# Macaron block (MoE, attention, MoE) on eight cores: down product by token, routing weight applied in the residual update

## The chip, the cores and the metric

One Trainium2 chip (trn2), eight cores, one program. The 16 sequences are shared out two to a core, the weights go to every core, and no core talks to another. The metric is the device time of the slowest core, in microseconds (us). TensorE is written PE below, VectorE DVE, ScalarE ACT, GpSimd POOL, as the profile has them.

## The reference

For each sequence of 256 tokens of 128 features: `x = x + 0.5*ffn(ln(x))`, `x = x + attn(ln(x))`, `x = x + 0.5*ffn(ln(x))`. The feed-forward is a mixture of eight routed experts and a shared one, each `(silu(x @ w_gate) * (x @ w_up)) @ w_down` with 256 hidden features:

```python
scores = jax.nn.softmax(x @ gate_w, axis=-1)
topk_w, topk_idx = jax.lax.top_k(scores, 2)
topk_w = topk_w / (jnp.sum(topk_w, axis=-1, keepdims=True) + 1e-20)
onehot = jax.nn.one_hot(topk_idx, E, dtype=x.dtype)
w_per_expert = jnp.einsum('nke,nk->ne', onehot, topk_w)
for e in range(E):
    hid = jax.nn.silu(x @ w_gate[e]) * (x @ w_up[e])
    y = y + w_per_expert[:, e:e + 1] * (hid @ w_down[e])
shared = jax.nn.silu(x @ ws_gate) * (x @ ws_up) @ ws_down
```

Both kernels compute all experts for all tokens. The attention has 16 heads of 8 features, each split in two halves of 4 with a causal softmax of its own, combined with a lambda per head.

## The kernel before

A core holds its two sequences (b = 0, 1) in `x_sb`, token-major: 128 partitions (tokens) by two blocks j of 128 features. There are four feed-forward runs f = 0 to 3 (run f works on b = f % 2; runs 0 and 1 ahead of the attention, 2 and 3 behind it), and in each nine experts, counted c = 9f + n. `ORDERS` gives the experts' order: the shared one first, in run 3 last.

**Steps of a run.** `stats`, `moments` (DVE), `power` (POOL, lines 670 and 671) and `normed` (DVE, 899) make the layer norm; `turn_x` (PE, 1217) turns it feature-major, `x_hi` and `x_lo` (740, 905) split it into a high and a low fp32r part. `gate` makes logits (PE) and then the routing weights `w_tok`, by some 16 small DVE steps from `gate_max` to `weights`; one of them, `below_one` (950), is a tensor-scalar operation from SBUF to SBUF. For each expert, `gate_proj` and `up_proj` make six matmuls each (lines 1209 to 1211: high by high, low by high, high by low; 256 tokens move over 128 weight columns). `silu` (ACT, 761 or 763) reads the gate product, `hidden` (DVE, 1011) multiplies it by the up product; in run 2 ACT makes tanh and a DVE step `silu_mul` (1002) more makes silu of it.

**Where the routing weight comes in.** `hid` is feature-major, so a weight of a token has to stand on every partition. `weights_hi` (DVE, a cast, 991) and `weights_lo` (995) split `w_tok`; `turn_w` (PE, 1236) turns them; `keep_w` (ACT, 748) keeps them; `spread` (PE, 1246, eight matmuls a run) copies each expert's row to all 128 partitions with the help of `pick`, a selection matrix that POOL makes at the start (`make_pick`, 607 to 610); `keep_spread` (ACT, 752) keeps that as `w_all`. `weigh_v` (DVE, 1020) multiplies `hid` (128 x 512) by it, for all 32 routed experts on DVE (`WEIGH_BY_VECTOR` names all of them). `down_proj` (PE, 1278) then makes two fp32 matmuls, `w_raw` standing and 256 tokens of `hid` moving, and the nine experts of a run are summed in one PSUM bank, `y_ps`. An fp32 matmul is two instructions in the trace. At the run's end come `y_out` (ACT, 768: factor 0.5, or 0.25 after tanh), `turn_y` (PE, 1286: back to token-major) and `add_y` (DVE, 1025: into `x_sb`).

**Order.** `plan()` writes out the order of steps on each engine before anything is built: a list scheduler with a duration for each part of a step (`PARTS`), expected times of arrival (`LOADED`, `CLEARED`), the longest way to the end as priority and a table of offsets (`AHEAD`, `PREFER`). Each engine then runs its list strictly in order and waits on semaphores. A step that uses a PSUM bank of the pool of five (`WORK_BANKS`) gets one by the plan.

**The start.** The SP queue issues x of sequence 0, the small inputs, the experts' weights one DMA each (384 KB), x of sequence 1 after the second of them and after waiting for x of sequence 0, the attention's weights last. ACT and DVE split each expert's gate and up weights (`split_hi` 728, `split_lo` 865). PE runs `WARM_UP` = 13 matmuls of 512 columns on the identity ahead of `turn_x`, and 2 behind it. `split_gate_lo` (DVE, 869) splits the router's weights; its input comes by the small DMA. When sequence 1 is normed, POOL clears `qs`, `ks`, `v1` and `kb` (624, 630 to 633, 638; four of these are 128 x 2048 memsets).

Of the kernel before, what the change touches and what calls it, by code (L numbers as in the profile page):

```python
# [19 lines left out]
F32 = mybir.dt.float32  # L20
# [7 lines left out]
P = 128  # L28
# [8 lines left out]
ORDERS = (RUNS - 1) * [ORDER] + [list(range(E)) + [E]]  # L37
# [21 lines left out]
SPLIT_BY_GPSIMD = ()  # L59
WEIGH_BY_VECTOR = (1, 2, 3, 4, 5, 6, 7, 8, 10, 11, 12, 13, 14, 15, 16, 17, 19, 20, 21, 22, 23, 24, 25, 26, 27, 28, 29, 30, 31, 32, 33, 34)  # L60
WORK_BANKS = 5
WARM_UP = (13, 2)
WARM_MATMUL = 0.215
PATIENCE = 0.09

AHEAD = (-105.6, -141.3, 2.6, 5.5, -2.2, 487.6)
NO_LEAD = (0,) * 6
PREFER = {
    "add_att": (0, 0, 3.4, 0.3, 0, 0), "add_y": (-8.7, -11.2, 0, 0, -8.8, 3.1), "all_odds": (-11.8, 28.3, 0, 0,
    13.5, 6), "balance": (-12.4, -4.4, 0, 0, -2.5, -31.4), "below_one": (2.5, 12.2, 0, 0, -1.6, -41),  # L70
    "best_two": (5, -4.3, 0, 0, 20.1, 7.1), "causal": (0, 0, 22.2, 0.7, 0, 0), "choose": (-7.1, -21.7, 0, 0,
    2.5, 2.9), "clear_k": (0, -0.5, 0, 0, 0, 0), "clear_q": (0, 9.1, 0, 0, 0, 0), "clear_v": (0, -10.8, 0, 0, 0,
    0), "combine": (0, 0, 1.7, 12.5, 0, 0), "compare": (-1.9, -2.8, 0, 0, -14.1, 4.5), "count": (7.5, -5.6, 0,
    0, -4.3, -11.3), "denominators": (0, 0, 18.6, -0.1, 0, 0), "down_proj": (-33.1, -3.3, 0, 0, -113.9, -13.5),
    "exp": (0, 0, -26, -18.7, 0, 0), "gate_max": (1.5, 2.1, 0, 0, -1.2, 0.7), "gate_proj": (0.4, 0.1, 0, 0,
    25.1, -10.6), "gate_tanh": (35, 3.1, 0, 0, -5.1, -24.1), "gated_v": (0, 0, 7.6, 5.3, 0, 0), "guess": (0, 0,
    -15.7, 15.9, 0, 0), "hidden": (0.2, -1.3, 0, 0, -48.4, 19.8), "inverse": (-6.5, -16.1, 0, 0, 0.1, 6.7),
    "invert_two": (7.9, -0.1, 0, 0, -5.6, -6.5), "keep_o": (0, 0, 2.6, -17.6, 0, 0), "keep_qkv": (0, 0, 3.6,
    -36, 0, 0), "keep_spread": (0.8, -45.4, 0, 0, -5.6, -4.1), "keep_w": (30.9, 0.4, 0, 0, -2.1, 5.7),
    "less_max": (-3.4, -1.6, 0, 0, -6.3, 0.2), "load_table": (-13.8, 0, 0, 0, 0, 0), "logits": (11.8, -11.4, 0,  # L80
    0, 16.9, -20.8), "lower": (-9.8, 33.7, 0, 0, 3, -8.2), "make_gain": (12.2, 0, 0, 0, 0, 0), "make_ident": (9,
    0, 0, 0, 0, 0), "make_lambda": (-5.4, 0, 0, 0, 0, 0), "make_mask": (37.1, 0, 0, 0, 0, 0), "make_pick":
    (-11.9, 0, 0, 0, 0, 0), "make_ranks": (-4.9, 0, 0, 0, 0, 0), "make_rotary": (-44.4, 0, 0, 0, 0, 0),
    "mean_sq": (0, 0, 3.7, -0.9, 0, 0), "mix": (0, 0, 0.3, -4.4, 0, 0), "moments": (-5.4, 7.7, 8.3, 2.8, 6.5,
    5.3), "newton": (0, 0, 3.8, 1.1, 0, 0), "normalise": (0, 0, -7.5, -10.4, 0, 0), "normed": (20.8, 27.4, 9.8,
    -1.2, -13.5, -6.5), "odds": (-1.9, -1, 0, 0, -3.5, 1.4), "out_proj": (0, 0, 9.6, -4.8, 0, 0), "place_k": (0,
    0, -8.2, -7.6, 0, 0), "place_q": (0, 0, 11.8, -1, 0, 0), "place_q2": (0, 0, -4.7, -21.9, 0, 0), "power":
    (8.4, 6.8, -24.5, 0.6, 14.7, 24), "project": (0, 0, 25.6, 2.1, 0, 0), "raise_two": (4.5, 1.8, 0, 0, 3.7,
    10.3), "rotate": (0, 0, 2.9, -0.7, 0, 0), "row_max": (0, 0, 5.2, -4.1, 0, 0), "scale_heads": (0, 0, 11.2,
    27.8, 0, 0), "score_max": (0, 0, -7.2, -76.9, 0, 0), "scores": (0, 0, -1.7, -5.4, 0, 0), "shift": (0, 0,  # L90
    15.7, 22.9, 0, 0), "shift_hi": (0, 0, -9.3, -1.3, 0, 0), "silu": (3.9, -3, 0, 0, 2, -2.4), "silu_mul": (0,
    0, 0, 0, 18.9, 0), "split_att_hi": (-1.3, 0, 0, 0, 0, 0), "split_att_lo": (0.8, 0, 0, 0, 0, 0),
    "split_gate_hi": (21, 0, 0, 0, 0, 0), "split_gate_lo": (5.4, 0, 0, 0, 0, 0), "split_hi": (21.1, 0, 0, 0, 0,
    0), "split_lo": (-616.4, 0, 0, 0, 0, 0), "spread": (45.2, 12.2, 0, 0, -2.1, 18.5), "stack": (0, 0, -0.4, 10,
    0, 0), "stack_hi": (0, 0, 16.6, -21, 0, 0), "stats": (1, -37.1, 0.4, -4, 8.8, 22.2), "sum_two": (-24.4,
    20.2, 0, 0, 0.8, -13.1), "times_lambda": (0, 0, 1.2, -34.6, 0, 0), "turn_k": (0, 0, -9, -6.2, 0, 0),
    "turn_o": (0, 0, -5, 5.1, 0, 0), "turn_q": (0, 0, -209, -1.8, 0, 0), "turn_q2": (0, 0, 0.9, -0.8, 0, 0),
    "turn_w": (2.8, 19.9, 0, 0, -48.6, 0.8), "turn_x": (-1.8, 10.9, -17.7, 24.3, 12.8, 24), "turn_y": (-19.5,
    -22.9, 0, 0, -6.7, -3), "turn_ya": (0, 0, -8.1, 12.8, 0, 0), "up_proj": (2.2, 2.9, 0, 0, 1.9, -0), "values":
    (0, 0, -62.3, -59.3, 0, 0), "warm_up": (0.9, 0, 0, 0, 0, 0), "weigh_v": (0.3, 8.4, 0, 0, 1.1, 6.3),  # L100
    "weights": (4.8, 1.7, 0, 0, -0.6, 4.4), "weights_hi": (10.2, -2.4, 0, 0, 2.6, 1.2), "weights_lo": (-7.5,
    16.7, 0, 0, -19.3, -21.8), "x_hi": (7.2, -50.3, 5.3, -7, -40.7, 6.5), "x_lo": (-28.2, -13.5, -1.8, -12.7,
    6.1, -9), "y_out": (-0.2, -5.8, 0, 0, -16, 5.6), "ya_hi": (0, 0, -5.6, 0.1, 0, 0), "ya_lo": (0, 0, -8.6, 1,
    0, 0),
# [38 lines left out]
LOADED = {"x": 5.0, "small": 4.7, "expert": 6.95, "next": 1.5, "att": 21.5}  # L143


def plan():
# [26 lines left out]
    step(G, "make_pick", at=0.8)  # L173
# [1271 lines left out]
```

## Time and profile before

| | us |
|---|---|
| median of 3 runs | 182.61 (181.3 to 182.62) |
| the profiled execution, device time | 182.19 |
| its span on the slowest core, core 2 | 180.5 |
| spans of the eight cores | 173.9, 175.0, 180.5, 175.0, 174.2, 175.2, 175.4, 174.9 |

| engine, core 2 | busy us | share |
|---|---|---|
| PE matmul | 168.5 | 93% |
| PE weight load | 135.1 | 75% |
| DVE | 132.7 | 74% |
| ACT | 89.9 | 50% |
| POOL | 52.3 | 29% |

The device time is the span of the slowest core and some 1.7 us around it. Matmuls overlap in the pipeline and the records show each from its issue to its end, so for PE the distance from start to start is the price, and busy time is no measure. The granted clock of PE has two levels here, 1.00 (2.4 GHz) and 0.50 (1.2 GHz).

### The profile page before, as it was taken

The page shows a single profiled execution, that of the slowest core. Times are in us where ns is not written, and L with a number is a line of the kernel's source. Part 1 is how long each engine was busy: PE and PEld are TensorE (multiplying, and loading weights), DVE is VectorE, ACT ScalarE, POOL GpSimd, SP SyncE. Part 2 cuts the span into 40 slices and gives each one's busy share as a digit, 9 for nine tenths or more (in the row PEclk, how much of TensorE's full clock was granted, in tenths as well). Part 3 has the DMA queues.
Part 4 walks back from the last instruction along what each step waited for, and adds up shares of the span by engine and source line. Part 5 has one row for each costly group of instructions (what it writes and reads, how often), then busy time and mean ns, then how long its engine had stood idle before and what let it go on. Part 6 is the DMA issues. An engine that isn't in the chain of part 4 may idle for free. (4 is left out here: it accounts for less than half of the span.)

```text
span 180.5 us, 3328 instructions; the slowest of 8 cores (173.9 to 180.5 us)
## 1 busy us (share of the span) xinstructions
PE 168.5 (93%) x1075; PEld 135.1 (75%) x1079; DVE 132.7 (74%) x396; ACT 89.9 (50%) x181; POOL 52.3 (29%) x123
## 2 busy tenths in 40 slices
PE   6879929999999999989999989999999999999992
PEld 5579928897899997566465555759778998999991
DVE  1377796695387989999971799976767898966640
ACT  3334617122642264789399458749944425272210
POOL 7424960000239100249456005724700020000000
PEclk9965995799999999999999999999999999999999
DMA  4997000000000000000000000000000000001001
GB/s 65 261 317 244 6 0 2 0 0 0 4 2 2 0 4 2 0 0 4 0 0 4 0 2 0 0 4 0 5 0 0 2 4 0 0 0 33 0 0 29
DMA packets 2688, 4.48 MB, mean 25 GB/s; under 512 B 368, under 2 KB 1520, under 8 KB 2672
## 3 DMA queue, kind: packets, MB, share of 16 engines
q1 hardware_dynamic: 2672, 4.27, 8.3%
q8 instruction: 9, 0.15, 0.3%
q14 instruction: 7, 0.06, 0.1%
HBM read 4.01 MB, written 0.26 MB: 24 GB/s over the span
## 5 line engine op out<-in xcount | busy, mean ns | idle before, releaser
L1209 PE MATMUL bank<-x_hi,w_hi 128*128 128x256 f32 x144 | 48.5, 336 | 0.0
L1211 PE MATMUL bank<-x_lo,w_hi 128*128 128x256 f32 x144 | 42.0, 292 | 0.0
L1210 PE MATMUL bank<-x_hi,w_lo 128*128 128x256 f32 x144 | 41.9, 291 | 0.0
L1278 PE MATMUL bank<-hid,w_raw 128*128 128x256 f32 x144 | 38.8, 399 | 0.0
L1011 DVE TENSOR_TENSOR hid<-act_g,bank 128x512 f32<-128x512 f32 x36 | 27.8, 772 | 13.2 <-PE bank L1211 10.8
L763 ACT ACTIVATE act_g<-bank 128x512 f32<-128x512 f32 x27 | 16.2, 599 | 33.2 <-PE bank L1211 33.2
L1209 PEld LDWEIGHTS bank<-x_hi,w_hi 128*128 128x128 f32 x144 | 28.9, 201 | 3.3 <-issue 1.4
L1111 DVE TENSOR_REDUCE mx<-bank 128x4 f32<-128x512 f32 x48 | 30.1, 681 | 1.7 <-PE bank L1338 1.5
L712 POOL TENSOR_SCALAR_AFFINE_SELECT probs<-probs 128x256 f32<-128x256 f32 (+1 forms) x48 | 22.6, 485 | 26.7 <-ACT probs L811 25.4
L1210 PEld LDWEIGHTS bank<-x_hi,w_lo 128*128 128x128 f32 x144 | 28.9, 201 | 0.7
L1278 PEld LDWEIGHTS bank<-hid,w_raw 128*128 128x128 f32 x144 | 26.5, 200 | 2.9
L1211 PEld LDWEIGHTS bank<-x_lo,w_hi 128*128 128x128 f32 x144 | 28.6, 199 | 0.0
L811 ACT ACTIVATE probs<-bank 128x512 f32<-128x512 f32 x48 | 25.8, 625 | 2.3 <-PE bank L1349 1.8
L1020 DVE TENSOR_TENSOR hid<-hid,w_all 128x512 f32<-128x512 f32 x32 | 21.8, 695 | 1.9 <-ACT w_all L752 1.4
L1338 PE MATMUL bank<-kb,q 128*128 128x512 f32 x48 | 22.2, 524 | 0.2 <-DVE mx L1111 0.2
L670 POOL TENSOR_SCALAR rstd<-mv 128x2 f32<-128x2 f32 x6 | 1.7, 289 | 57.5 <-DVE mv L889 57.5
L1349 PE MATMUL bank<-q,kb 128*128 128x512 f32 x32 | 11.6, 429 | 0.3 <-ACT probs L811 0.2
L752 ACT COPY w_all<-bank 128x512 f32<-128x512 f32 x16 | 8.7, 595 | 5.7 <-PE bank L1246 5.7
L1337 PE MATMUL bank<-mask_b,ident_b 128*128 128x512 bf16 x28 | 10.8, 386 | 0.5 <-DVE mx L1111 0.3
L1338 PEld LDWEIGHTS bank<-kb,q 128*128 128x128 f32 x48 | 9.3, 194 | 0.9 <-issue 0.5
L865 DVE TENSOR_TENSOR w_lo<-w_raw,w_hi 128x512 fp32r<-128x512 f32 x9 | 10.0, 1108 | 0.0
L819 ACT COPY o_sb<-bank 128x512 f32<-128x512 f32 x8 | 4.8, 605 | 8.6 <-PE bank L1368 8.6
(149 smaller groups left out, 253.8 us busy)
## 6 DMA issues: line engine op xcount, KB each, us to landing
w_raw<-in_experts_dram SPq DMA_DIRECT2D x9, 384.0 KB, 8.5
x_sb<-in_x_dram SPq DMA_DIRECT2D x2, 128.0 KB, 3.9
out_dram<-x_sb SPq DMA_DIRECT2D x2, 128.0 KB, 2.5
wa_raw<-in_att_w_dram SPq DMA_DIRECT2D x1, 176.0 KB, 10.2
small<-in_small_dram SPq DMA_DIRECT2D x1, 28.0 KB, 2.4
```

The source lines that it names most:

```text
L712: g.affine_select(out=v, in_=v, compare_op=ALU.is_ge, fill=0.0, base=0, pattern=pat, channel_multiplier=-1).then_inc(causal_done, 1)
L763: s.activation(act_g[:, c % 2, :], g_ps[:], ACT.Silu).then_inc(g_read, 1)
L811: read_bank(s.activation(probs[:, hp % 2, j, :], ps_of("mix", b, u)[:], ACT.Exp, scale=float(HALF) ** -0.5), "mix", b, u)
L1011: v.tensor_tensor(hid[:, c % 3, :], act_g[:, c % 2, :], u_ps[:], ALU.mult).then_inc(hid_done, 1)
L1020: v.tensor_tensor(hv, hv, wv, ALU.mult).then_inc(weighed_dve, 1)
L1111: read_bank(v.tensor_reduce(mx[:, b, c, half, rep, :], ps_of("scores", b, u)[:].rearrange("p (r k) -> p r k", r=KVH), AX.X, ALU.max), "sco ...
L1209: t_.matmul(o, a_hi, m_hi, start=start, stop=False)
L1210: t_.matmul(o, a_lo, m_hi, start=False, stop=False)
L1211: return t_.matmul(o, a_hi, m_lo, start=False, stop=stop)
L1278: ins = t_.matmul(y_ps[:, 0:SEQ], w_raw[:, e, 2, k], hid[:, c % 3, m], start=n == 0 and h == 0, stop=n == NE - 1 and h == 1)
L1338: t_.matmul(o, q1[:, half, rep, qt * P:(qt + 1) * P], kb[:, b, half, :, kt * P:(kt + 1) * P], start=not diagonal, stop=True).then_inc(unit ...
L1349: ins = t_.matmul(o[:], kb[:, b, half, j, 0:P], q2[:, half, i0:i0 + 2, :], start=True, stop=True)
```

## The change

- `down_proj` makes the product token-major: `hid` stands, `w_raw` moves. Four fp32 matmuls of 128 moving columns take the place of two of 256, into a bank of the pool, one bank an expert. It waits for `hidden` alone.
- `collect(c)` on DVE, two instructions an expert: `x_sb += share * y`, reading the product from PSUM; the share is the weight of the partition's token, which now has the 0.5 or 0.25 in it.
- `weights_hi`, `weights_lo`, `turn_w`, `keep_w`, `spread`, `keep_spread`, `weigh`, `y_out`, `turn_y`, `add_y` and `make_pick` are gone. `WORK_BANKS` is 6.
- The shared expert is first in run 3 too.
- The first expert's weights come in two pieces, the gate's part (128 KB) ahead of the small inputs, the rest behind them; each has its own split. x of sequence 1 is issued without a wait and has its own semaphore.
- `split_gate_lo` is placed behind `x_lo(0)`. Warm-up is 10 matmuls and 4, and `gate_proj(0)` waits for both.
- The last sequence is stored in two DMAs, one for each block of tokens, the first as soon as its block is collected.
- The tables `AHEAD`, `PREFER`, `PATIENCE` and `LOADED` have new values, so the order of steps changes throughout.

```diff
-ORDERS = (RUNS - 1) * [ORDER] + [list(range(E)) + [E]]
+ORDERS = RUNS * [ORDER]
...
-WARM_UP = (13, 2)
+PIECES = [(0, 0), (0, 1)] + [(n, None) for n in range(1, NE)]
+WORK_BANKS = 6
+WARM_UP = (10, 4)
...
-    step(V, "split_gate_lo", after=[("split_gate_hi",)])
+    step(V, "split_gate_lo", after=[("split_gate_hi",), ("x_lo", 0)])
...
+            step(T, "down_proj", c, after=[("hidden", c)])
+            step(V, "collect", c, after=[("down_proj", c), back("collect", 1), None if ORDERS[f][n] == E else ("weights", f)],
+                 frees_bank=("down_proj", c))
...
+            load_x(0)
+            sp.dma_start(w_raw[:, ORDER[0], 0:1], experts[ORDER[0]][:, 0:1]).then_inc(w_loaded[0], 16)
             sp.dma_start(small[:], small_in).then_inc(small_loaded, 16)
+            sp.dma_start(w_raw[:, ORDER[0], 1:3], experts[ORDER[0]][:, 1:3]).then_inc(w_loaded[1], 16)
+            for n in range(1, NE):
+                sp.dma_start(w_raw[:, ORDER[n]], experts[ORDER[n]]).then_inc(w_loaded[n + 1], 16)
                 if n == 1:
+                    load_x(1)
...
+            b = BATCH - 1
+            sp.wait_ge(tile_done, 1)
+            sp.dma_start(tiles[b][:, 0], x_sb[:, b, 0]).then_inc(x_stored, 16)
+            bank_used(sp, "down_proj", RUNS * NE - 1)
+            sp.dma_start(tiles[b][:, 1], x_sb[:, b, 1]).then_inc(x_stored, 16)
...
-                made["weights", f] = self_.mark(v.tensor_tensor(w_tok[:], chosen[:], by_token(rtop), ALU.mult))
+                made["weights", f] = self_.mark(v.scalar_tensor_tensor(out=w_tok[:, f], in0=chosen[:], scalar=step_scale(f),
+                                                                       in1=by_token(rtop), op0=ALU.mult, op1=ALU.mult))
...
+            def collect(c):
 
                 f, b, n, e = halves(c)
+                dve.wait_ge(down_done, c + 1)
+                if e != E:
+                    self_.after(made["weights", f])
+                if n:
+                    bank_used(dve, "down_proj", c - 1)
+                elif f >= BATCH:
+                    bank_used(dve, "out_proj", b)
+                y = ps_of("down_proj", c)
+                for j in range(SUB):
+                    share = step_scale(f) if e == E else w_tok[:, f, j, e:e + 1]
+                    ins = v.scalar_tensor_tensor(out=x_sb[:, b, j, :], in0=y[:, j * DIM:(j + 1) * DIM], scalar=share,
+                                                 in1=x_sb[:, b, j, :], op0=ALU.mult, op1=ALU.add)
+                    if c == RUNS * NE - 1 and j == 0:
+                        ins.then_inc(tile_done, 1)
+                read_bank(ins, "down_proj", c)
...
             def down_proj(c):
+
                 f, b, n, e = halves(c)
-                hidden_weighed(pe, c)
-                if n == 0 and f:
-                    pe.wait_ge(y_done, f)
-                for h in range(2):
-                    k, m = slice(h * P, (h + 1) * P), slice(h * SEQ, (h + 1) * SEQ)
-                    ins = t_.matmul(y_ps[:, 0:SEQ], w_raw[:, e, 2, k], hid[:, c % 3, m],
-                                    start=n == 0 and h == 0, stop=n == NE - 1 and h == 1)
+                pe.wait_ge(hid_done, c + 1)
+                bank_free(pe, "down_proj", c)
+                for j in range(SUB):
+                    for h in range(2):
+                        tokens = slice(h * SEQ + j * P, h * SEQ + (j + 1) * P)
+                        ins = t_.matmul(ps_of("down_proj", c)[:, j * DIM:(j + 1) * DIM], hid[:, c % 3, tokens],
+                                        w_raw[:, e, 2, h * P:(h + 1) * P], start=h == 0, stop=h == 1)
                 ins.then_inc(down_done, 1)
```

## Rows read from the trace of the kernel before

**Rows 1.** Spans and mean granted TensorE clock of three cores

```profile
core 1: 175.0 us, clock 0.979
core 2: 180.5 us, clock 0.962
core 6: 175.4 us, clock 0.977
```

**Rows 2.** Windows of core 1: stretch, busy us (instructions) by engine, clock, DMA share, GB/s

```profile
9.10:10.60 1.50, 0.00 (x0) 0.00 (x0) 1.49 (x7) 0.39 (x1) 0.00 (x0) 1.00 0.99 334
11.00:17.00 6.00, 6.00 (x29) 6.00 (x30) 4.01 (x18) 2.69 (x6) 1.50 (x3) 0.50 0.85 260
40.00:160.00 120.00, 118.33 (x816) 91.20 (x816) 96.83 (x307) 70.16 (x143) 36.14 (x84) 1.00 0.01 3
```

**Rows 3.** Timeline of core 2 around 21 us: start, duration, engine, line, operation

```profile
20.38 1.82 POOL L638 MEMSET kb<- 128x2048 f32 x1
...
21.11 4.62 DVE L991 CAST w_parts<-w_tok 128x16 fp32r<-128x16 f32 x1
...
22.14 1.81 POOL L624 MEMSET qs<- 128x2048 f32 x1
...
25.99 0.29 PE L1236 MATMUL bank<-ident_r,w_parts 128*16 128x128 f32 x2 [3.60 <-DVE w_parts L995]
```

**Rows 4.** Timeline of core 1, the same cast

```profile
21.65 1.24 DVE L991 CAST w_parts<-w_tok 128x16 fp32r<-128x16 f32 x1
```

**Rows 5.** Timeline of core 1, the start

```profile
4.53 1.08 POOL L610 TENSOR_SCALAR_AFFINE_SELECT pick<-pick 16x1024 fp32r<-16x1024 f32 x1
...
4.81 0.82 DVE L869 TENSOR_TENSOR gw_lo<-small,gw_hi 128x8 fp32r<-128x8 f32 x1 [4.81 <-ACT gw_hi L732]
5.56 0.47 DVE L882 BATCH_NORM_STATS2 st<-x_sb 128x6 f32<-128x128 f32 x2
...
8.12 0.44 PE L1217 MATMUL bank<-ident_r,xn 128*128 128x128 f32 x2 [0.63 <-DVE xn L899]
...
9.11 0.49 DVE L882 BATCH_NORM_STATS2 st<-x_sb 128x6 f32<-128x128 f32 x2 [1.04 <-DMA x_sb<-in_x_dram]
...
10.11 0.42 DVE L905 TENSOR_TENSOR x_lo<-bank,x_hi 128x256 fp32r<-128x256 f32 x1
...
10.67 0.29 PE L1209 MATMUL bank<-gw_hi,x_hi 128*128 128x8 f32 x1 [1.65 <-DVE x_lo L905]
```

**Rows 6.** Timeline of core 2, the first norm

```profile
4.33 0.47 DVE L882 BATCH_NORM_STATS2 st<-x_sb 128x6 f32<-128x128 f32 x2
```

**Rows 7.** Chain that ended last on core 2: start, us, what

```profile
159.00 1.14 PE bank L1246 x8
...
172.68 0.86 PE bank L1278 x4
...
176.88 0.39 ACT y_sb L768
...
177.80 0.42 DVE x_sb L1025
```

**Rows 8.** Timeline of PE on core 2, near 20 us and near 37 us

```profile
20.49 0.25 PE L1210 MATMUL bank<-gw_hi,x_lo 128*128 128x8 f32 x1
20.61 0.25 PE L1211 MATMUL bank<-gw_lo,x_hi 128*128 128x8 f32 x1
...
37.20 0.28 PE L1209 MATMUL bank<-x_hi,w_hi 128*128 128x256 f32 x1
37.31 0.28 PE L1210 MATMUL bank<-x_hi,w_lo 128*128 128x256 f32 x1
```

**Rows 9.** Groups of instructions of core 2, by shape: count, busy us, mean ns

```profile
L1020 DVE TENSOR_TENSOR hid<-hid,w_all 128x512 f32<-128x512 f32 x32 | 21.8, 695 | 1.9 <-ACT w_all L752 1.4
...
L1149 DVE TENSOR_TENSOR an<-bank,rden 128x64 f32<-128x64 f32 x8 | 1.8, 222 | 0.4
...
L1025 DVE TENSOR_TENSOR x_sb<-x_sb,bank 128x256 f32<-128x256 f32 x4 | 1.7, 418 | 6.0 <-PE bank L1286 6.0
```

More of the change, by code:

```diff
@@ L58 @@
 TANH_RUNS = (2,)
-SPLIT_BY_GPSIMD = ()
-WEIGH_BY_VECTOR = (1, 2, 3, 4, 5, 6, 7, 8, 10, 11, 12, 13, 14, 15, 16, 17, 19, 20, 21, 22, 23, 24, 25, 26, 27, 28, 29, 30, 31, 32, 33, 34)
-WORK_BANKS = 5
-WARM_UP = (13, 2)
+PIECES = [(0, 0), (0, 1)] + [(n, None) for n in range(1, NE)]
+WORK_BANKS = 6
+WARM_UP = (10, 4)
 WARM_MATMUL = 0.215
-PATIENCE = 0.09
-AHEAD = (-105.6, -141.3, 2.6, 5.5, -2.2, 487.6)
+PATIENCE = 0.08
+AHEAD = (154.6, 54.4, 8.6, 21.3, 53.3, 802.6)
 NO_LEAD = (0,) * 6
 PREFER = {
[L69 to L104, printed above, removed]
-}
@@ L108 @@
-UNIT = {"spread", "scores", "mix", "values"}
-BANKED = UNIT | {"turn_x", "logits", "turn_w", "turn_y", "project", "turn_k", "turn_q", "turn_q2", "turn_o", "turn_ya",
-                 "out_proj"}
+    "add_att": (0, 0, 1.5, -1.4, 0, 0), "all_odds": (-12.1, -7.3, 0, 0, 17.8, -6.3), "balance": (-2, 30.5, 0, 0,
+    -9.8, 5.4), "below_one": (0.9, 10.3, 0, 0, -17.5, -0.6), "best_two": (-13.3, 19.9, 0, 0, -11.8, 11.8),
+    "causal": (0, 0, -13.9, 12.4, 0, 0), "choose": (-52.2, 26.9, 0, 0, -17.4, -28), "clear_k": (0, -0.2, 0, 0,
@@ L142 @@
 CLEARED = {"q": (9.0, 20.0), "v": (9.0, 60.0), "k": (20.0, 30.0), "mask": 40.0}
-LOADED = {"x": 5.0, "small": 4.7, "expert": 6.95, "next": 1.5, "att": 21.5}
+LOADED = {"x": (3.6, 9.6), "small": 5.0, "expert": (5.7, 6.9, 8.6, 10.6, 12.0, 13.5, 15.0, 16.5, 18.0, 19.5), "att": 21.0}
 def plan():
@@ L179, in plan @@
     step(S, "split_gate_hi", at=LOADED["small"])
-    step(V, "split_gate_lo", after=[("split_gate_hi",)])
-    for n in range(NE):
-        step(S, "split_hi", n, at=LOADED["expert"] + n * LOADED["next"])
-        step(G if n in SPLIT_BY_GPSIMD else V, split_lo(n)[0], n, after=[("split_hi", n)])
+    step(V, "split_gate_lo", after=[("split_gate_hi",), ("x_lo", 0)])
+    for n in range(len(PIECES)):
+        kind = "split" if PIECES[n][1] is None else "split_first"
+        step(S, kind + "_hi", n, at=LOADED["expert"][n])
+        step(V, kind + "_lo", n, after=[(kind + "_hi", n)])
     step(S, "split_att_hi", at=LOADED["att"])
@@ L205, in gate @@
                      "best_two": ["balance"], "all_odds": ["odds"], "choose": ["best_two", "odds"], "sum_two": ["choose"],
-                     "raise_two": ["sum_two", "all_odds"], "invert_two": ["raise_two"], "weights": ["invert_two"],
-                     "weights_hi": ["weights"], "weights_lo": ["weights_hi"]}
+                     "raise_two": ["sum_two", "all_odds"], "invert_two": ["raise_two"], "weights": ["invert_two"]}
         for name, earlier in builds_on.items():
-            step(V, name, f, after=[(k,) if k == "make_ranks" else (k, f) for k in earlier]
-                 + [("turn_w", f - 1) if f and name == "weights_hi" else None])
-        step(T, "turn_w", f, after=[("weights_lo", f), ("spread", f - 1, 3) if f else None])
-        step(S, "keep_w", f, after=[("turn_w", f)], frees_bank=("turn_w", f))
-        for q in range(E // 2):
-            step(T, "spread", f, q, after=[("keep_w", f), ("make_pick",)])
-            step(S, "keep_spread", f, q, after=[("spread", f, q)], frees_bank=("spread", f, q))
+            step(V, name, f, after=[(k,) if k == "make_ranks" else (k, f) for k in earlier])
     def ffn(f, l):
@@ L288, in plan @@
         stage = f
-        norm(f, [], at=LOADED["x"] + 2.7 * f)
+        norm(f, [], at=LOADED["x"][f])
         gate(f, f)
@@ L296, in plan @@
         stage = BATCH + b
-        norm(BATCH + b, [("add_y", b)])
+        norm(BATCH + b, [("collect", (b + 1) * NE - 1)])
         attention(b)
@@ L1185, in _ @@
                     "all_odds": all_odds, "choose": choose, "sum_two": sum_two, "raise_two": raise_two,
-                    "invert_two": invert_two, "weights": weights, "weights_hi": weights_hi, "weights_lo": weights_lo,
-                    "silu_mul": silu_mul, "hidden": hidden, "weigh_v": weigh, "add_y": add_y,
+                    "invert_two": invert_two, "weights": weights,
+                    "silu_mul": silu_mul, "hidden": hidden, "collect": collect,
                     "mean_sq": mean_sq, "guess": guess, "newton": newton, "scale_heads": scale_heads,
```

220 lines of the change are left out of this document (78 added, 142 removed), and 14 rows, old and new, of the table PARTS.

## The prediction

> **What bounds the kernel now.** First the spans of the cores. Seven of the eight need about 175 us, the second slowest 175.4, and core 2 alone 180.5; the metric is core 2's [rows 1]. So there are two questions: what costs a usual core its 175 us, and what costs core 2 5.1 us more. I take core 1 for the first.
>
> The windows of core 1 answer the first. From 40 to 160 us PE shows work in 118.33 of 120 us, DVE in 96.83, and from 11 to 17 us PE is busy all the time at a granted clock of 0.50; from 9.1 to 10.6 us it does nothing [rows 2]. PE sets the pace, with DVE not far behind, and its start is late and slow.
>
> The timeline of core 2 answers the second. A cast of 16 elements, `weights_hi`, takes 4.62 us, because it starts inside POOL's memset of `kb` and ends only when two more memsets behind it are done; PE idles 3.60 us for its result [rows 3]. On core 1 the same cast starts inside the same memset and takes 1.24 us [rows 4]. The difference is luck in who gets the port between two memsets.
>
> The timeline of the start comes third. On core 1 `split_gate_lo` on DVE (869) waits for the router's weights, then for POOL's select on `pick` (4.53 to 5.61), and `stats` of sequence 0 begins at 5.56; then `stats` of sequence 1 waits until 9.11 for its DMA, with `x_lo(0)` (905) queued behind it, and so PE begins its first product at 10.67 [rows 5]. On core 2, where line 869 fell between two selects, `stats` began at 4.33, so x is there by then [rows 6]. Last, the chain: it ends in a run of down products, each 0.86 us for four instructions, then ACT 0.39, the turn, and DVE's add from 177.80 to 178.22 [rows 7].
>
> **The change, part by part.** The sum is made against the span of 180.5 us.
>
> *The cast goes.* The longest stall on DVE and what follows from it (PE idle, then a second stretch at the low clock) is core 2's lead over the next slowest core: 180.5 - 175.4 = 5.1 us [rows 1]. It goes if no other DVE operation of that kind meets the memsets. -5.1.
> The Trainium skill, SBUF — State Buffer, section Who interferes with whom, says that a VectorE instruction in a two-port mode and a GpSimd instruction exclude each other for a whole instruction, whoever starts first. By that rule the wait is one memset at most, as on core 1 with its 1.24 us [rows 4]; the 4.62 us of core 2 are more [rows 3].
>
> *The start.* `make_pick` and the early `split_gate_lo` go, so `stats(0)` starts at some time before 4.33, I take 4.0: 1.6 us earlier on a usual core [rows 5, 6]. `stats(1)` no longer stands ahead of `x_lo(0)`: that has its input 0.49 + 0.37, say 0.9 us, after the turn at 8.12 instead of starting at 10.11, another 1.1 us [rows 5]. Together 2.7 us; the first 128 KB of weights are asked for ahead of what now brings 384 KB in time, so they don't bind. Four warm-up matmuls instead of two fall in the gap and cost nothing while PE waits for `x_lo`; without that cover they cost two of 0.21 us each (512 columns at 2.4 GHz). -2.7, from -1.2 to -3.3.
>
> *The clock.* On core 1 PE worked from 11 to 17 us at 1.2 GHz, after 0.63 us and 1.65 us of idle [rows 2, 5]. With x turned at about 6.5 us and ten warm-up matmuls until 6, the products follow without a gap. If the low stretch doesn't come, six to seven us at half speed are worth 3.4. But DVE is then what the experts' start waits for (splitting nine experts beside `hidden`), so I count 2.5; bounds 0 and 3.4.
>
> *PE's work.* Removed: `spread`, four times 1.14 us [rows 7] = 4.6; three `turn_y` of two 128-column instructions at 0.11 [rows 8] = 0.7; four `turn_w`, at most 8 x 0.12, I take 0.5. Sum 5.7 (the fourth `turn_y` is in the tail). Added: a down product is eight instructions of 128 columns instead of four of 256. Its column time stays: four take 0.86, so 0.215 for 256 columns and 0.107 for 128. What can grow is the floor of a weight load. The trace has no fp32 product of 128 columns. From below: 0.107 each, nothing added. The nearest rows: products with only 8 moving columns and a 128-column weight load follow at 0.12, and fp32r ones of 256 columns at 0.11 to 0.12 [rows 8]. I take 0.118: 8 x 0.118 - 0.86 = 0.08, times 36 = +2.9. From above: an instruction as dear as now, 0.215, is the rival below. Net 5.7 - 2.9 = -2.8.
>
> *DVE's work.* Removed: `weigh_v` 21.8 us and `add_y` 1.7 [rows 9]. Added: 72 halves of `collect`, 128 elements from PSUM. Nearest rows: 64 elements from PSUM 0.222, 256 elements 0.418 [rows 9]; on the line between them 0.287, so 20.7 us, bounds 16.0 and 30.1. The net is -2.8 us, from -7.5 to +6.6. I count nothing: from 40 to 160 us PE hides it [rows 2]; where that cover is gone, half of it, from -2 to +3.3, reaches the end. ACT loses `keep_spread`, `keep_w` and `y_out` and isn't near a bound. `collect` waits on PE, and behind it on DVE stands the next `hidden`, on which the next `up_proj` waits; six banks let PE run on meanwhile.
>
> *The tail.* From the last down product (176.88) to the end of `add_y` (178.22) are 1.34 us [rows 7]. `collect` takes 0.29 and about 0.2 for its second half: -0.8. The last store is half as large; I count nothing for it.
>
> Sum: 5.1 + 2.7 + 2.5 + 2.8 + 0.8 = 13.9, so a span of 166.6 us. The profiled execution took 182.19 for a span of 180.5, 1.7 more: 168.3 us. It stands 0.4 below the median of the runs.
>
> **The rivals.**
> *Dear small products: slower.* If an instruction costs 0.215 whatever its columns, a down product costs 8 x 0.215 = 1.72 instead of 0.86, over 36 of them +31.0. The other gains are 5.1 + 2.7 + 2.5 + 5.7 + 0.8 = 16.8, so 196.4 us. It decides from 16.8 / 288 = 0.058 more an instruction, at 0.166. Against it: pairs at 0.11 and 0.12 with the same load of weights [rows 8]. Chance 0.04.
> The Trainium skill, TensorE: Matmul & The Clock Gate, section Part 3: Packing small matmuls — row/col tiling, has it that a weight load overlaps matmuls in flight only if it goes to another row group. By that rule, with that page's 128 columns over 1.2 GHz for a load, load and product add to an estimated 0.213 and the time is this rival's; the trace doesn't agree, since its loads of 128 columns go by in 0.11 to 0.12 with the product in it [rows 8].
>
> *The stall finds another victim.* `below_one` and `normed` are one-source operations from SBUF to SBUF, as the cast is, the memsets stay, and the routing of sequence 0 comes later in the order while they come earlier. On one of eight cores the bad draw is enough, since the slowest counts. 168.3 + 5.1 = 173.4. Chance 0.15.
>
> *DVE takes over at the start.* In run 0 an expert needs split, `hidden` and `collect` on DVE, and the routing and second norm come on top. Then PE's faster clock is spent on waiting: the 2.5 and half of the 2.7 are lost, 172.1 us. For it: DVE is busy for 1.49 of the 1.5 us before the first product and 4.01 of 6 while PE crawls [rows 2]. Against it: weighing at 0.695 an expert makes way for about 0.57 [rows 9]. Chance 0.13.
>
> *It does nothing.* Both of these and the dear end of `collect`: 168.3 + 5.1 + 3.8 + 3.3 = 180.5, about where it was. Chance 0.03.
>
> **How the numbers follow.** My forecast has 0.60, with its own range 164 to 171: below, the clock's full 3.4, 2 us from DVE and a quick start; above, the low clock or a dear `collect`. Below 164 is 0.05. The range of 164 to 174 takes in both rivals on the faster side, together 0.88. About 1% is what a measurement of this kernel can tell from no change. Faster by over 1% is 0.60 + 0.05 + 0.15 + 0.13 = 0.93, within 1% 0.03, slower 0.04.
>
> **What would show it.** In the changed kernel's trace: no DVE operation over 1.3 us around the memsets, and the eight spans within 1.5 us; `stats(0)` by 4.0 and the first expert's product by 8; a granted clock of 1.00 from 8 us on; down products of 0.94 us for eight instructions; collects of about 0.29; the last collect ending 0.5 us after the last product. I am wrong if the products are 0.15 apart or more, if one core stands out by 5 us again, or if DVE shows no idle time while PE has gaps in the first 30 us.

## The result and the profile after

The changed kernel takes 165.06 us (median of 4 runs, 164.86 to 166.68), the kernel before 182.62: a ratio of 0.9067, 95% interval 0.8991 to 0.9143. The profiled execution took 164.98 us for a span of 163.2. I had predicted 168.3, with 164 to 171 for the case that came. Some executions run with cores of one die at a granted clock near 0.82 and take some 15 to 17 us longer; all times here are of the others, which leaves two of four for the third collect and five of six for the two queues.

The spans of the cores, three of eight, answer to [rows 1]; the others lie between them:

```profile
core 2: 162.0 us, clock 1.000
...
core 4: 163.2 us, clock 0.998
core 5: 161.8 us, clock 1.000
```

No core stands out by 5 us any more: here it is 1.4 us from the shortest to the longest. In the execution of 166.68 us it is 3.6 (161.3 to 164.9), and its three longest cores have a mean clock of 0.99; what that is comes with the last experiment. Core 4 is read below.

The start, from its timeline (start, duration, engine, line, operation, idle before and releaser), answers to [rows 5]:

```profile
3.10 0.49 DVE L814 BATCH_NORM_STATS2 st<-x_sb 128x6 f32<-128x128 f32 x2 [3.10 <-DMA x_sb<-in_x_dram]
...
6.60 0.42 DVE L837 TENSOR_TENSOR x_lo<-bank,x_hi 128x256 fp32r<-128x256 f32 x1 [0.35 <-ACT x_hi L683]
...
7.08 0.39 PE L1136 MATMUL bank<-x_hi,w_hi 128*128 128x256 f32 x1
...
7.93 0.16 DVE L801 TENSOR_TENSOR gw_lo<-small,gw_hi 128x8 fp32r<-128x8 f32 x1
```

The norm starts as soon as x lands, and `gw_lo` takes 0.16 us instead of 0.82. PE begins 3.6 us earlier than in [rows 5]. The windows of core 4 show what it does with that (stretch, busy us and instructions of PE, PEld, DVE, ACT, POOL, then clock, DMA share, GB/s), to be set against [rows 2]:

```profile
7.00:10.00 3.00, 2.70 (x19) 2.21 (x18) 1.17 (x6) 1.04 (x3) 0.00 (x0) 1.00 0.95 287
10.00:20.00 10.00, 7.93 (x65) 7.65 (x66) 8.46 (x25) 6.00 (x11) 0.95 (x2) 1.00 0.74 239
20.00:30.00 10.00, 9.96 (x84) 9.53 (x83) 8.69 (x26) 3.96 (x8) 8.22 (x8) 1.00 0.00 1
...
60.00:70.00 10.00, 8.83 (x48) 5.37 (x47) 10.00 (x32) 6.48 (x13) 6.46 (x22) 1.00 0.01 2
70.00:160.00 90.00, 89.67 (x712) 72.71 (x713) 71.86 (x232) 50.17 (x97) 23.65 (x50) 1.00 0.01 3
```

The clock is 1.00 from the first product on. But from 10 to 20 us PE has gaps of 2.07 us. What they wait for is seen in the timeline and in the first pieces of the chain that ended last (start, us, what):

```profile
9.96 0.62 ACT L671 CAST w_hi<-w_raw 128x512 fp32r<-128x512 f32 x1 [1.27 <-DMA w_raw<-in_experts_dram]
...
11.36 0.39 PE L1136 MATMUL bank<-x_hi,w_hi 128*128 128x256 f32 x1 [1.57 <-DVE w_lo L797]
```

```profile
4.18 9.15 DMA w_raw<-in_experts_dram
13.35 0.63 ACT w_hi L671
14.62 0.69 DVE hid L933
```

The longest gap ends with a split on DVE, but the split waited for the cast on ACT, and the cast for a load. The chain too begins with a load, which lands at 13.35 us. It does so on cores 0, 2, 3, 4 and 7; on the other three, which are among the shortest (161.8 to 162.1 us), it runs instead through PE's warm-up and the routing on DVE. So at the start the arriving weights bind five cores, the slowest among them, and DVE three. After 20 us PE is all but full, with 0.5 us of gaps from 30 to 60, but for 1.17 us at the attention's beginning, where DVE is full.

The memsets are still there. POOL and DVE on core 4 beside them, answering to [rows 3, 4]:

```profile
20.81 0.60 DVE L831 TENSOR_SCALAR xn<-x_sb,mv,rstd 128x128 f32<-128x128 f32 x2
...
23.71 0.81 DVE L948 SCALAR_TENSOR_TENSOR x_sb<-bank,w_tok,x_sb 128x128 f32<-128x128 f32 x2
24.43 0.68 DVE L933 TENSOR_TENSOR hid<-act_g,bank 128x512 f32<-128x512 f32 x1
```

```profile
22.74 1.81 POOL L581 MEMSET qs<- 128x2048 f32 x1
...
28.00 1.81 POOL L595 MEMSET kb<- 128x2048 f32 x1
```

What DVE runs beside them keeps its usual duration. The one operation of the cast's kind nearby, `xn`, is over ahead of them, and must be: in the code the memsets wait for `xn_done`.

The chain, and then the groups of core 4 by shape, answer to [rows 7 to 9]:

```profile
156.71 0.89 PE bank L1191 x8
...
160.38 0.35 DVE x_sb L948
```

```profile
L1191 PE MATMUL bank<-w_raw,hid 128*128 128x128 f32 x288 | 38.0, 276 | 0.0
...
L948 DVE SCALAR_TENSOR_TENSOR x_sb<-bank,w_tok,x_sb 128x128 f32<-128x128 f32 x64 | 19.5, 345 | 9.7 <-PE bank L1191 9.0
...
L948 DVE SCALAR_TENSOR_TENSOR x_sb<-bank,x_sb 128x128 f32<-128x128 f32 x8 | 1.9, 284 | 0.8 <-PE bank L1191 0.8
```

Eight instructions of a down product take 0.89 us, 0.111 each, against 0.86 for four before [rows 7]. The two halves of the last `collect` end at 160.99, 0.64 after the last product (160.35).

So 17.3 us went from the longest span. I held three theories on them: the stall of one core gave some 5; the start and its clock gave some 5; PE's smaller work and the shorter tail gave the rest. The rivals were that the stall had only to do with the old order of work, that DVE binds (at the start, or everywhere), and that the planner's new order, which my sum had not priced at all, was what paid.

### The profile page after: what moved, and what is told of

The parts are those of the page before. It is cut to its first block, busy times and chain, and to the rows that moved or that the text cites. A ratio compares the mean times of both kernels' runs of the same rounds, so it can differ in the third digit from the quotient of the medians.

```text
span 163.2 us, 3533 instructions; the slowest of 8 cores (161.8 to 163.2 us)
## 1 busy us (share of the span) xinstructions
PE 154.4 (95%) x1174; PEld 129.2 (79%) x1174; DVE 127.3 (78%) x425; ACT 80.6 (49%) x158; POOL 48.7 (30%) x120
## 4 chain that ended last, share of the span: by engine, by line
PE 77%; DVE 10%; DMA 6%; issue 3%; SPq 2%; ACT 0%; DVEq 0%
PE bank L1191 19%; PE bank L1136 11%; PE bank L1138 10%; PE bank L1137 10%; DMA w_raw<-in_experts_dram 6%; PE bank L1270 5%; PE bank L1244 5%; PE bank L1255 4%; DVE mx L1038 4%; PE bank L1243 3%; PE bank L1258 2%; PE bank L1284 2%; PE bank L1219 2%; PE bank L1274 2%; DVE hid L933 2%
## 5 line engine op out<-in xcount | busy, mean ns | idle before, releaser
L1136 PE MATMUL bank<-x_hi,w_hi 128*128 128x256 f32 x144 | 44.5, 309 | 2.8 <-DVE w_lo L797 1.6
L1191 PE MATMUL bank<-w_raw,hid 128*128 128x128 f32 x288 | 38.0, 276 | 0.0
L1191 PEld LDWEIGHTS bank<-w_raw,hid 128*128 128x128 f32 x288 | 35.0, 191 | 0.4 <-DVE hid L933 0.4
L697 ACT ACTIVATE act_g<-bank 128x512 f32<-128x512 f32 x27 | 16.1, 598 | 36.7 <-PE bank L1138 32.0
L1136 PEld LDWEIGHTS bank<-x_hi,w_hi 128*128 128x128 f32 x144 | 27.2, 189 | 6.1 <-DVE hid L933 2.5
L933 DVE TENSOR_TENSOR hid<-act_g,bank 128x512 f32<-128x512 f32 x36 | 24.6, 683 | 5.0 <-PE bank L1138 4.9
L1137 PEld LDWEIGHTS bank<-x_hi,w_lo 128*128 128x128 f32 x144 | 27.2, 189 | 0.0
L948 DVE SCALAR_TENSOR_TENSOR x_sb<-bank,w_tok,x_sb 128x128 f32<-128x128 f32 x64 | 19.5, 345 | 9.7 <-PE bank L1191 9.0
L695 ACT ACTIVATE act_g<-bank 128x512 f32<-128x512 f32 x9 | 5.4, 600 | 9.8 <-PE bank L1138 9.8
L1255 PEld LDWEIGHTS bank<-q,kb 128*128 128x128 f32 x32 | 5.9, 188 | 3.7 <-issue 2.2
L1270 PE MATMUL bank<-probs,v 128*32 128x512 f32 x64 | 8.5, 605 | 0.0
## 6 DMA issues: line engine op xcount, KB each, us to landing
wa_raw<-in_att_w_dram SPq DMA_DIRECT2D x1, 176.0 KB, 10.5
```

The costliest lines, as they stand in the source:

```text
L933: v.tensor_tensor(hid[:, c % 3, :], act_g[:, c % 2, :], u_ps[:], ALU.mult).then_inc(hid_done, 1)
L948: ins = v.scalar_tensor_tensor(out=x_sb[:, b, j, :], in0=y[:, j * DIM:(j + 1) * DIM], scalar=share, in1=x_sb[:, b, j, :], op0=ALU.mult, op ...
L1136: t_.matmul(o, a_hi, m_hi, start=start, stop=False)
L1137: t_.matmul(o, a_lo, m_hi, start=False, stop=False)
L1191: ins = t_.matmul(ps_of("down_proj", c)[:, j * DIM:(j + 1) * DIM], hid[:, c % 3, tokens], w_raw[:, e, 2, h * P:(h + 1) * P], start=h == 0, ...
L1255: ins = t_.matmul(o[:], kb[:, b, half, j, 0:P], q2[:, half, i0:i0 + 2, :], start=True, stop=True)
```

## The experiments

Spans are of the profiled execution. "After" is the changed kernel at 165.06.

**The cast with two sources, alone.** In the kernel before:

```
-                made["weights_hi", f] = self_.mark(v.tensor_copy(w_parts[:, :, 0:E], w_tok[:]))
+                made["weights_hi", f] = self_.mark(v.tensor_tensor(w_parts[:, :, 0:E], w_tok[:], w_tok[:], ALU.max))
```

> The kernel before with one instruction in another form: weights_hi on VectorE is a maximum of w_tok with itself (two sources) instead of a copy; plan and all else stay. Theory (the 5 us of the slowest core are the copy's bad draw against POOL's memsets): the instruction takes under 0.3 us on every core, the second stretch at the low clock on core 2 is gone, all eight spans lie within 2 us of 175, and the time falls by about 5 us to 177. Rival (core 2 or its die is slow for another reason, as its clock suggests): one span stays near 180 and the time stays within 1 us of the kernel before.

Measured: 177.0 us (176.89 to 177.47, 4 runs), 5.8 less than the kernel before beside it. The longest span is 175.2, and the answer for its buffer on core 3 shows the operation at 172 ns:

```profile
L991 DVE TENSOR_TENSOR w_parts<-w_tok x4: 110/172/177, 21.9 to 151.5; 128x16 fp32r<-128x16 f32 x4
```

So the one instruction was worth the whole lead of the slowest core, and the longest span falls to that of a usual core. The kernel before shows the same by itself: of the 25 executions of it beside these experiments, four have no core over 176.0 us and take 177.16 to 177.74 us; the other 21 have one to five cores at 179.0 or more and take 181.45 to 183.32. From here on 177.0 is the base for the rest of the change: 12 us are left to explain.

**The cast put back after the change, twice.** First ahead of the sixth routed expert's collect:

```
+        spare = sb("spare", [P, SUB, E], F32R)
...
+                if c == 6:
+                    v.tensor_copy(spare[:], w_tok[:, 0])
```

> The changed kernel with one copy of 16 elements, SBUF to SBUF, put in front of collect(6) on VectorE, which on core 1 stands inside the memsets of 23.2 to 28.5 us; its result is not used. Theory: on a usual core it waits out one memset, 1 to 1.8 us, and some or all of that is hidden behind TensorE; where the draw is bad it waits for two or three memsets, the core loses 3 us or more, and the time of the slowest core rises by 1 to 5 us with a wider spread between the cores. Rival (VectorE has slack enough by now): no more than 0.5 us.

Measured: 165.05 us. The cast stood at 29.5 us on core 4, just behind the last memset, and took 0.175 us. It missed its place, so this says nothing. The second kernel differs in `c == 2`:

> The changed kernel with one 16-element cast of the routing weights put back on VectorE, before the collect of the second expert of run 0, which in the changed kernel stands near 24.6 us, inside GpSimd's three memsets (21.3 to 29.7 us on all cores). Its result is not used. Theory (the cast waits while GpSimd holds its memsets): the cast takes over 1 us instead of the 0.11 to 0.18 us of the same operation elsewhere, on some cores over 4 us, and the time grows by up to that wait, 0 to +5 us (165 to 170), more in one execution than in another. Rival (the wait was bound to the place in the old order, or to the work behind it): the cast takes under 0.2 us on every core and the time stays at 165.1 +- 0.5 us.

Measured: 170.96 us (170.35 to 172.51, 4 runs). DVE and POOL of core 0 (span 170.5), then DVE of core 1 (162.5):

```profile
25.59 4.81 DVE L947 CAST spare<-w_tok 128x16 fp32r<-128x16 f32 x1
```

```profile
25.06 1.81 POOL L596 MEMSET kb<- 128x2048 f32 x1
26.81 1.81 POOL L582 MEMSET qs<- 128x2048 f32 x1
28.56 1.81 POOL L596 MEMSET kb<- 128x2048 f32 x1
```

```profile
23.74 1.32 DVE L947 CAST spare<-w_tok 128x16 fp32r<-128x16 f32 x1
```

On seven cores the cast ends with the memset that it fell into, after 1.30 to 1.32 us. On core 0 it ends when the last of three is done, and the next product has waited for it. PE of core 0, timeline and windows:

```profile
27.34 1.05 PE L1194 MATMUL bank<-w_raw,hid 128*128 128x128 f32 x8
32.55 0.58 PE L1139 MATMUL bank<-x_hi,w_hi 128*128 128x256 f32 x1 [4.15 <-DVE hid L934]
```

```profile
32.50:36.00 3.50, 3.46 (x16) 3.46 (x17) 1.20 (x3) 0.49 (x1) 0.00 (x0) 0.50 0.00 0
36.00:39.50 3.50, 3.50 (x21) 3.32 (x21) 1.41 (x4) 0.11 (x1) 0.00 (x0) 0.67 0.00 0
```

PE idles 4.15 us and then finds itself at 1.2 GHz, which costs another 3.46 x 0.50 + 3.50 x 0.33 = 2.9. Together 7.0 us; core 0 is 8.0 longer than core 1. In the other three executions the long core was 3, 3 and 2, at 168.3 to 169.1, with no second one. The stall is thus neither of the old order nor of one core: it is a draw on each core, lost here 4 times in 32 to judge by the spans, and the metric is that of the loser. The fast side, 1.3 us, was hidden: the other cores' spans are 162.4 to 163.8.
The Trainium skill, SBUF — State Buffer, section Who interferes with whom, has a VectorE instruction in a two-port mode and a GpSimd instruction exclude each other for a whole instruction. By that rule the wait is one memset at most; on seven cores the trace agrees (1.30 to 1.32), on core 0 it doesn't (4.81).

**The old start, with the new down product.** `make_pick` ahead of the norm, `split_gate_lo` first on DVE, `stats(1)` ahead of the first split, one load for the first expert, x of sequence 1 asked for after a wait, warm-up of 13 and 2. All other steps keep the order of the changed kernel:

```
+    V.remove(("split_gate_lo", ()))
+    V.insert(0, ("split_gate_lo", ()))
+    V.remove(("stats", (1,)))
+    V.insert(V.index(("split_first_lo", (0,))), ("stats", (1,)))
+    G.insert(G.index(("make_ranks", ())) + 1, ("make_pick", ()))
```

> The changed kernel with the start of before, all else in the same order: make_pick on POOL, split_gate_lo first on VectorE, stats of sequence 1 ahead of x_lo(0), first weights in one DMA behind the small inputs, x of sequence 1 issued after a wait, warm-up 13 and 2. Theory (the start was worth 2.7 us of waiting and the clock up to 3.4): the first product begins about 10 us instead of 7.1, the clock falls to 0.50 for 3 to 7 us, and the time rises by 4.5 to 6.5 us. Rival (VectorE and the arrival of weights bind the start, so the clock is worth little): the time rises by 2.5 us or less.

Measured: 169.19 us (168.69 to 169.34), +4.1. First product at 10.54 us, and on core 4:

```profile
10.60:17.00 6.40, 6.40 (x29) 6.19 (x30) 3.60 (x13) 2.47 (x6) 0.00 (x0) 0.50 0.91 277
```

The late start is 3.5 us, and 6.4 us at half pace are 3.2 more. Of these 6.7 us, 4.1 reach the end. Not every core falls to the low clock, and the spans of this one execution tell the two apart:

```profile
core 4: 166.9 us, clock 0.980
core 5: 164.4 us, clock 1.000
```

In the four executions the cores with a mean clock of 1.00 stand at 163.8 to 164.6 us, those with 0.98 or less at 166.4 to 167.5; the changed kernel's with 1.00 at 161.3 to 163.2. So on a core the late start alone costs about 2.0, and the low stretch behind it 2.7 more. The two parts of the change divide here: the start with its clock is worth 4.1, and the token-major product with all the rest, the order of work too, is 177.0 - 169.19 = 7.8.

**No warm-up.** `for _ in range((0, 0)[k])`:

> The changed kernel without any warm-up matmul, same order. Theory: the first products run at 1.2 GHz (six matmuls 0.21 us apart instead of 0.12) until the clock rises, some 3.5 to 7 us later; if that reaches the end in full the time rises by 1.7 to 3.4 us. Rival (TensorE waits for VectorE and the weights' arrival in this stretch anyway, 2.1 us idle from 10 to 20 us on core 4): 1 us or less.

Measured: 166.44 us (166.15 to 166.68), +1.4. PE of core 4, at the start and some 6 us later, and its windows from 10 to 13 us:

```profile
8.10 0.41 PE L1136 MATMUL bank<-x_hi,w_hi 128*128 128x256 f32 x1
8.31 0.41 PE L1137 MATMUL bank<-x_hi,w_lo 128*128 128x256 f32 x1
...
14.72 0.28 PE L1136 MATMUL bank<-x_hi,w_hi 128*128 128x256 f32 x1
14.84 0.28 PE L1137 MATMUL bank<-x_hi,w_lo 128*128 128x256 f32 x1
```

```profile
10.00:13.00 3.00, 3.00 (x14) 2.79 (x14) 2.63 (x10) 0.80 (x3) 0.00 (x0) 1.00 1.00 328
```

Products are 0.21 apart (1.2 GHz) from the first on until about 13 us on cores 2, 4 and 6, and until 15 to 16.5 on the others, against 0.12 later. Half of 5.6 to 8.8 us is 2.8 to 4.4 us of PE's time. Half of it or less reaches the end, because at full clock PE has gaps here anyway. In the changed start the clock is worth 1.4; behind the late start above it was 2.7 on a core. My 2.5 lies between the two.

**Two queues.** The second piece of the first expert and the next expert's weights asked for by ACT, so that their requests leave earlier:

> The changed kernel with two of the first loads, the up and down part of expert one and the whole of expert two, issued by ScalarE's queue at its start instead of SP's, the other loads moving up. Theory (TensorE's longest waits from 9.8 to 15 us are for weights whose loads are issued late, one after another): expert two's weights are split 1 us earlier or more, TensorE's idle time from 10 to 20 us falls below 1.5 us, and the time falls by 0.5 to 1.2 us. Rival (the loads arrive at the rate of the transfers, 250 to 330 GB/s, whoever issues them, and ScalarE is held up by issuing): within 0.4 us of the changed kernel or slower.

Measured: 168.28 us, +3.2. DMA issues on core 3 (line, engine, count, KB each, median us from issue to landing) of this kernel and of the changed one:

```profile
x_sb<-in_x_dram SPq DMA_DIRECT2D x2, 128.0 KB, 6.0
...
small<-in_small_dram SPq DMA_DIRECT2D x1, 28.0 KB, 6.9
```

```profile
x_sb<-in_x_dram SPq DMA_DIRECT2D x2, 128.0 KB, 4.5
...
small<-in_small_dram SPq DMA_DIRECT2D x1, 28.0 KB, 3.8
```

With the large loads asked for early, the small ones that the start waits for land later. The norm began at 3.8 to 5.1 us on the eight cores instead of 2.9 to 3.1, the first product at 9.0 to 10.1.

**Prices of PE and DVE.** Three kernels load one engine. The first puts eight 256-column products, the size of the old `spread`, ahead of each run's logits:

```
+                for _ in range(E):
+                    t_.matmul(ps_of("logits", f)[:, 0:SEQ], ident_r[:], x_hi[:, l % 2, :], start=True, stop=True)
```

> The changed kernel with TensorE's spreading work put back: eight fp32r matmuls of 256 columns on the identity in front of each run's logits (their result is overwritten), 32 in all, 0.12 to 0.14 us each, so 0.95 to 1.14 us a run. Theory (TensorE sets the pace everywhere, so its removed work counts in full): +3.8 to +4.6 us. Rival (the gain of the token-major part came mostly from VectorE, ScalarE and shorter waits): +2 us or less.

Measured: 167.4 us (167.28 to 167.53), +2.3. The second, `for j in (0, 0, 1)` in `down_proj`, computes one half twice:

> The changed kernel with the products of the first block of tokens made twice: twelve TensorE instructions a down product instead of eight, 36 times 4 times 0.111 us = 16.0 us more of TensorE's time. Theory (TensorE is the bound from the first expert to the last): +14.5 to +16. Rival (waits on VectorE and on weights take a good part of the time, as they did at the start): +11 us or less. The ratio to 16.0 says what a microsecond of TensorE work is worth.

Measured: 178.6 us (178.37 to 178.69), +13.5:

```profile
L1191 PE MATMUL bank<-w_raw,hid 128*128 128x128 f32 x432 | 53.5, 275 | 0.0
```

144 instructions at 0.111 are 16.0 us, so 0.85 us of the end for each us of PE. The third adds a scaled read of the bank to each `collect`, into a spare buffer, 36 more instructions:

> The changed kernel with a third instruction in each collect, of the same form, from the same bank, with its result put aside: 36 more on VectorE, 0.284 us each, about 0.23 from start to start, 8.3 us in all. Theory (VectorE lies behind TensorE, as counted in the prediction, where half of an excess at most reached the end): +1 to +4 us. Rival (VectorE sets the pace as much as TensorE): +6 us or more. Under +1 us VectorE's relief can't explain any of the gain that was not predicted.

Measured: 167.83 and 169.24 us, +2.8 and +4.2 (the longest core of the second had a clock of 0.99) for 36 operations of 287 ns, by the group's row 10.3 us of DVE:

```profile
L947 DVE SCALAR_TENSOR_TENSOR spare<-bank,x_sb 128x128 f32<-128x128 f32 x36 | 10.3, 287 | 9.7 <-PE bank L1194 8.7 <-DVE w_tok L918 0.5
```

So a microsecond more of PE's work costs 0.85, one of DVE's 0.3 to 0.4. In `spread`'s case 2.3 us came from about 4. Its first batch sits in the start, at 8.2 us on core 4, where PE waits for weights later anyway; the other three are an estimated 24 x 0.12 = 2.9 us, and 2.3 is 0.8 of that.

**The order of work.** The changed kernel with the planner's constants of before (`PATIENCE`, `AHEAD`, `PREFER`), and the kernel before with the new ones:

> The changed kernel with the planner's constants (the patience, the leads by stage and the preferences by step) of the kernel before; the steps new with the change get the lead of their stage alone. Everything is computed as in the changed kernel; only the order in which the four engines go through it differs. Theory of the order (about 3 us of the gain that my sum did not hold came from a better order): 168 to 171 us. Rival (the gain is of the parts that were taken away, the order is worth nothing): within 0.8 us of the changed kernel, 164.3 to 165.9.

> The kernel before with the planner's constants of the changed kernel (those of steps it does not share fall to the lead of the stage). The other side of the same question. If the new constants were better for any kernel, it gains 2 us or more against the kernel before in its undisturbed executions (177.2, or 182.6 with the long wait). If constants only fit the kernel they were found for, it loses 0 to 5 us. If the order is worth nothing, it stays within 1 us of one of those two times.

Measured: 177.08 us (176.72 to 177.26) and 198.39 us (197.82 to 200.13). I had expected 3 us, not 12. Windows of core 1, with the old constants and then as changed:

```profile
10.00:20.00 10.00, 7.87 (x42) 7.60 (x43) 7.41 (x29) 4.22 (x8) 5.03 (x11) 0.66 0.72 222
...
80.00:100.00 20.00, 17.31 (x138) 10.20 (x138) 14.98 (x59) 15.64 (x35) 10.84 (x23) 1.00 0.00 1
100.00:130.00 30.00, 28.26 (x188) 18.48 (x188) 21.98 (x62) 18.28 (x36) 11.81 (x26) 1.00 0.00 1
```

```profile
10.00:20.00 10.00, 9.22 (x76) 8.98 (x77) 9.36 (x29) 6.09 (x11) 0.94 (x2) 1.00 0.69 227
...
80.00:100.00 20.00, 20.00 (x143) 12.87 (x143) 16.76 (x50) 16.28 (x33) 8.77 (x19) 1.00 0.01 2
100.00:130.00 30.00, 30.00 (x249) 24.96 (x248) 24.15 (x80) 16.19 (x32) 8.56 (x19) 1.00 0.01 2
```

With the constants of the other kernel PE has gaps (4.4 us from 80 to 130) and in its start a fall of the clock. The new ones are no better in themselves, since they cost the kernel before 16 us. Each set fits one kernel. The steps that only one kernel has (`collect` here, `spread` and `weigh_v` there) have no entry in the other's table, so part of the 12 and 16 us may be for what is missing and not for what is wrong in it. What is shown is that the order counts for as much as all of the change but the stall.

**The shared expert last in the last run.** `ORDERS = (RUNS - 1) * [ORDER] + [list(range(E)) + [E]]`:

> The changed kernel with the shared expert last instead of first in the last run, as the kernel before had it; that is the one part of the change besides the constants that moves work in the last run. With the shared expert first, VectorE has a whole expert of cover for the last gate's routing chain; with it last, the first expert's collect needs the routing weights at once, but its gate and up products do not. Theory (the order of the last run gave part of the 2.3 us by which that run got shorter): +0.5 to +2 us, 165.6 to 167.1. Rival (nothing hangs on it, since a collect trails its product and two banks take the products meanwhile): within 0.4 us of 165.05.

Measured: 165.49 us (164.37 to 166.47), within the spread of after. That part of the order is worth nothing that shows here. But its profiled execution (166.47) shows what a mean clock of 0.99 is, on core 4 (span 164.7), after a wait of 1.40 us for `hid`:

```profile
15.00:20.00 5.00, 4.62 (x26) 4.62 (x27) 3.26 (x10) 3.36 (x6) 0.95 (x2) 0.66 0.48 179
```

PE falls to the low clock for a stretch at the start, which costs 5.00 x 0.34 = 1.7 us. In the four executions of the changed kernel 4 of 32 cores have a mean clock of 0.99 and spans of 163.3 to 164.9, probably from the same; no trace of one was taken. The new start has made that fall rare and has not ended it.

None of these beats the changed kernel.

## Why the prediction came out, point by point

**The stall: right.** Predicted 5.1; alone it gave 5.8 from the time. What follows it is as I had read it: the idle time, then a second stretch at the low clock, now shown in the same core (4.15 and 2.9). The rival that it finds another victim did not come. For `normed` it could not, since the memsets wait for its result; I had overlooked that, and 0.15 was too much for `below_one` alone. Where a cast does fall in among the memsets, the stall is back.

**The start and its clock: right in kind, 1.1 too large.** Predicted 2.7 + 2.5 = 5.2, measured 4.1. The norm began at 3.10, not 4.0, and PE 3.6 us earlier. The division depends on what is taken first: behind the late start the clock is worth 2.7 and the start 2.0 on a core; with the start already early the clock is worth 1.4. What the working missed is that the two gains meet the same wait. It let only the first 128 KB of weights be a bound, and found that they don't bind. They don't, but the later loads do: on the slowest core the chain begins with one that lands at 13.35. The rival "DVE takes over at the start" is half true: on the three cores 1, 5 and 6 it is DVE. The forecast lost not 3.8 to it but 1.1 to both bounds.

**PE's work: right in its direction, too small.** The term "net -2.8" failed in both halves. A down product cost 0.03 more, not 0.08: 36 x (0.89 - 0.86) = +1.1 instead of +2.9. And what left PE was more than 5.7. Summed over PE's timeline of the kernel with the two-source cast (core 3, from each start to the next, waits left out), `spread` holds PE for 5.5 us, `turn_w` for 1.05 and the three `turn_y` ahead of the tail for 0.47. I had 4.6 for `spread`, from the chain's row of 1.14 for eight. That is right where the eight follow each other, in runs 0 and 3 (1.13 and 1.14); in runs 1 and 2 they come in pieces, a pair at 0.43, and take 1.71 and 1.53. So PE lost 7.0 and gained 1.1: -5.9. At 0.85 of the end for each that is an estimated 5.0, and with the tail's 0.7 and DVE's relief below some 6 of the 7.8 measured. I don't call this division shown, as the order changes along with it and the 32 products put back cost only 2.3 where they stood.

**Dear small products: did not come.** 0.111 an instruction with a weight load of its own, far from the 0.166 at which it would have decided.
The Trainium skill, TensorE: Matmul & The Clock Gate, section Part 3: Packing small matmuls — row/col tiling, has it that a load overlaps only if it goes to another row group; the estimate from that page was 0.213. Here 288 loads into all rows went by in 0.111 with their products, so the trace doesn't agree.

**DVE: counted at nothing, about right.** `collect` takes 345 ns where the weight comes from memory and 284 where it is a constant; I had 0.287 for both. So collects are 19.5 + 1.9 = 21.4 us, against 23.5 removed. The net is -2.1 us; at 0.3 to 0.4 of the end for each us of DVE, that is under 1 us.

**The tail:** 0.64 us from last product to last collect, predicted 0.5; before it was 1.34, so -0.7 instead of -0.8.

**What the sum left out: the order.** It took for granted that after the change PE's time would be as full as before. It is (89.67 of 90 us from 70 on), but with the old constants it would not have been, and 12 us more would have been spent. The forecast held because the diff refits them; my text never priced that, and to that extent it was luck. It was luck too that the misses pull against each other: the stall gave 0.7 more than predicted, the start 1.1 less, all the rest 7.8 instead of 2.8 + 0.8 = 3.6. What part of the refit pays in which stage stays open.

## What to carry to other kernels

When one core of several is longer, look in its trace for a short operation that takes microseconds beside a long one of another engine. The price is the wait, the idle time of whoever needs its result and then PE's slow stretch (4.8, 4.15 and 2.9 us here), and with eight cores even a rare draw is paid often: in all four executions with the cast put back, in 21 of 25 of the kernel before. Give such an operation a second source, or keep it away in time, and check the distance.

Of gains at the start, only what the next late thing lets through counts: 6.7 us became 4.1. And if the order of work is fitted to the durations, refit it before you judge a change: with the order of before, this one, at 177.08, would have looked like the cure of the stall alone.

## What the hardware showed that I had not expected

- A cast of 16 elements waits through three memsets (4.81 and 4.62 us) on some cores, and through the rest of one (1.24 to 1.92 us) on the others of the same execution, at the same place in the same program.
- A matmul of 128 columns with its own load of 128 columns follows the last one in 0.111 us, no more than a 256-column fp32r one.
- The same operation from PSUM costs 345 ns with its factor read from memory and 284 with a constant.
- After 4.15 us of idle PE works at 1.2 GHz again, in the middle of a full program. Without a warm-up its products are 0.21 apart, although the windows' clock column says 1.00: there the distance of the products tells the clock, not the column.
- With large loads asked for earlier on a second queue a 28 KB one took 3.1 us longer to land (6.9 instead of 3.8).
